# A sliding-window transformer layer on eight cores: one query tile's probabilities by row and turned by a DMA, and two pairs of PSUM banks that swap roles

**Profiler page.** The page is one execution under the profiler, slowest core; times in us unless marked ns, Lnnn a source line. Parts: engine busy times, 40 slices in busy tenths (PEclk is TensorE's granted clock), DMA queues, the critical chain, the costliest instruction groups (busy, mean ns, idle before and its releaser), DMA issues.

```text
span 1562.2 us, 40216 instructions; the slowest of 8 cores (1559.3 to 1562.2 us)
## 1 busy us (share of the span) xinstructions
PE 1542.1 (99%) x17624; PEld 934.1 (60%) x17624; DVE 926.1 (59%) x1569; ACT 683.5 (44%) x1002; POOL 393.1 (25%) x570
## 2 busy tenths in 40 slices
PE   7999999999999999999999999999999999999998
PEld 5677877878788888874444444444444444444443
DVE  4778999999999887744553353453452543542323
ACT  4576677777778866662232131231231221321211
POOL 2344555556555666760000000000000000000000
PEclk9999999999999999999999999999999999999999
DMA  9644445454454646778534143234342251332002
GB/s 198 129 117 93 92 102 114 108 105 114 100 121 86 141 93 89 113 151 270 175 116 123 67 135 108 84 119 106 98 128 87 96 148 61 115 94 81 27 22 74
DMA packets 137534, 171.75 MB, mean 110 GB/s; under 512 B 70160, under 2 KB 103184, under 8 KB 135056
## 3 DMA queue, kind: packets, MB, share of 16 engines
q1 hardware_dynamic: 127536, 141.90, 32.3%
q0 software_dynamic: 9824, 27.27, 11.2%
HBM read 126.15 MB, written 58.72 MB: 118 GB/s over the span
## 4 chain that ended last, share of the span: by engine, by line
PE 98%; DMA 1%; DVE 0%; ACT 0%; issue 0%; SPq 0%; POOL 0%; ACTq 0%; POOLq 0%
PE ps L878 27%; PE ps L850 26%; PE ps L832 21%; PE ps L801 8%; PE ps L763 5%; PE ps L751 5%; PE ps L712 4%; PE ps L868 1%; DMA wq_sb<-wq 1%; PE ps L819 0%; DMA x_sb<-x 0%; PE ps L724 0%; DVE neg_sb L961 0%; PE ps L736 0%; PE ps L780 0%
## 5 line engine op out<-in xcount | busy, mean ns | idle before, releaser
L850 PE MATMUL ps<-x2T_sb,w_sb 128*128 128x512 bf16 x1888 | 408.8, 379 | 0.0
L1099 ACT ACTIVATE pT_sb<-ps 128x1024 bf16<-128x1024 f32 x320 | 327.4, 1023 | 169.1 <-PE ps L763 165.2
L1188 POOL TENSOR_TENSOR pT_sb<-pT_sb,masks_sb 128x512 bf16<-128x512 bf16 (+1 forms) x320 | 308.0, 963 | 228.4 <-ACT pT_sb L1099 227.5
L961 DVE TENSOR_REDUCE neg_sb<-ps 128x2 f32<-128x1024 f32 (+2 forms) x256 | 305.8, 1195 | 60.1 <-PE ps L712 57.4
L850 PEld LDWEIGHTS ps<-x2T_sb,w_sb 128*128 128x128 bf16 x1888 | 184.7, 98 | 222.5
L832 PE MATMUL ps<-wv_sb,xnT_sb 64*128 64x512 bf16 x1088 | 278.0, 376 | 0.8 <-ACT qT_sb L1125 0.4
L832 PE MATMUL ps<-xnT_sb,wk_sb 64*128 64x512 bf16 (+1 forms) x1104 | 278.2, 367 | 0.0
L832 PE MATMUL ps<-xnT_sb,wq_sb 64*128 64x512 bf16 (+1 forms) x1104 | 270.6, 354 | 0.0
L878 PE MATMUL ps<-w2a_sb,hb_sb 128*128 128x512 bf16 x992 | 219.2, 379 | 0.0
L801 PE MATMUL ps<-v_sb,pT_sb 64*128 64x65 bf16 x4944 | 201.2, 190 | 0.4 <-issue 0.4
L801 PEld LDWEIGHTS ps<-v_sb,pT_sb 64*128 64x128 bf16 x4944 | 183.8, 94 | 28.0 <-issue 12.7
(11 more groups left out here) (105 smaller groups left out, 1678.0 us busy)
## 6 DMA issues: line engine op xcount, KB each, us to landing
x_sb<-x SPq DMA_DIRECT2D x62, 512.0 KB, 4.7
ctx<-cx_sb SPq DMA_DIRECT2D x64, 256.0 KB, 2.9
xo_sb<-x SPq DMA_DIRECT2D x32, 512.0 KB, 3.9
o<-f_sb SPq DMA_DIRECT2D x31, 512.0 KB, 2.9
cl_sb<-ctx SPq DMA_DIRECT2D x28, 512.0 KB, 4.1
x<-x_sb SPq DMA_DIRECT2D x28, 512.0 KB, 5.0
w2b<-w POOLq DMA_DIRECT2D x64, 128.0 KB, 3.3
w_sb<-w POOLq DMA_DIRECT2D x32, 256.0 KB, 5.4
```

Of the source, the lines that this page charges most:

```text
L850: mm = pe.matmul(ps_h[n % 4], w1[:, ci * 1024 + e8 * 128:ci * 1024 + e8 * 128 + 128], x2T[:, e8 * 512:e8 * 512 + 512], start=(e8 == 0), st ...
L961: v.reduce_max(nb[:, 2 * p:2 * p + 2], ps_S.rearrange("p (h k) -> p h k", h=2)[:, :, 0:n], axis=AX, negate=True)._wait_ge(s_S, pair_no(u, ...
L1099: a.activation(pT[u % 2][:, 1024 * p:1024 * p + 1024], ps_T, ACT.Exp)._wait_ge(s_T, pair_no(u, p)).then_inc(s_ex, 1)
L1188: g.tensor_tensor(part, part, mask, op=ALU.mult)._wait_ge(s_ex, pair_no(u, p)).then_inc(s_mk, 1)
```

**Old kernel.**

| | before |
|---|---|
| median of 3 timed runs | 1564.55 us |
| the profiled execution | 1563.99 us |
| its span on the slowest core | 1562.2 us (all cores 1559.3 to 1562.2) |
| TensorE busy | 1542.1 us (99%) |
| VectorE busy | 926.1 us (59%) |
| ScalarE busy | 683.5 us (44%) |
| GpSimd busy | 393.1 us (25%) |
| mean granted TensorE clock | 0.998 |
| matmuls of the selection matrix (L751) | 2560, busy 144.5 us |
| matmuls of the scores with keys on partitions (L763) | 992, busy 140.4 us |
| a transpose of a 128x1024 tile by DMA, issue to landing | 4.0 us (median of 28) |

**Reference program.**

```python
def _L0_attn_ref(hidden_states, Wq, bq, Wk, bk, Wv, bv):
    ...
    q = split_heads((hidden_states @ Wq.T + bq) * scale)
    k = split_heads(hidden_states @ Wk.T + bk)
    v = split_heads(hidden_states @ Wv.T + bv)
    # inside the window: band |i - j| <= 256
    scores = jnp.einsum('bhcqd,bhckd->bhcqk', qc, kc)
    scores = jnp.where(valid[None, None], scores, -jnp.inf)
    probs = jax.nn.softmax(scores, axis=-1)
    out = jnp.einsum('bhcqk,bhckd->bhcqd', probs, vc)
    ...
x = x + _layernorm(_L0_attn_ref(_layernorm(x, axis=-1), ...), axis=-1)
x = x + _layernorm(_L0_ffn_ref(_layernorm(x, axis=-1), ...), axis=-1)   # relu(x W1 + b1) W2 + b2
```

**Patch.** Each unit's scores with keys on the partitions now take four fills of a bank pair, 16 blocks of 128x128 for each head where there were 20. Four of the fourth query tile's five key blocks (the four that its own fill with queries on the partitions holds) are exponentiated by row, straight from PSUM, with the maximum as bias, masked where needed, and turned by one DMA transpose for both heads into the place in `pT` where the fifth fill stood. The fill order of "S" is turned so that this tile's scores come last and stay in the banks until then. The two bank pairs swap roles with each unit: the second computation of unit u uses the pair that held the first of unit u + 1. The list of work is built from times on one line with fractions of a slot, and not slot by slot. The bias b2 now shares its place with the new tiles and is loaded after the last transpose. Cut to its core:

```diff
-PAIR_OF = {3: 0, 4: 1, 2: 2, 7: 2, 0: 3, 5: 3, 1: 4, 6: 4}
-PAIR_TILES = {0: (3,), 1: (4,), 2: (2, 7), 3: (0, 5), 4: (1, 6)}
-MASKED = {0: (384, 512, 0), 1: (0, 128, 128), 2: (256, 512, 0), 3: (0, 256, 0), 4: (128, 384, 0)}
-
-
-def q_range(t):
-    return max(0, t - 4), min(3, t)
+BLOCKS = (((2, 0), (2, 1), (2, 2), (0, 0)), ((3, 0), (3, 1), (3, 2), (6, 2)), ((7, 3), (4, 0), (4, 1), (4, 2)),
+          ((1, 0), (1, 1), (5, 1), (5, 2)))
+RUNS = ([(2, 0, 3, 0), (0, 0, 1, 3)], [(3, 0, 3, 0), (6, 2, 1, 3)], [(7, 3, 1, 0), (4, 0, 3, 1)], [(1, 0, 2, 0), (5, 1, 2, 2)])
+MASKED = {0: (256, 512, 0), 1: (384, 512, 256), 2: (0, 256, 256), 3: (128, 384, 128)}
+PLACE = {block: (p, i) for p, blocks in enumerate(BLOCKS) for i, block in enumerate(blocks)}
+PLACE.update({(3 + i, 3): (4, i) for i in range(4)})
...
-        at_a, at_b = 1, pairs // 2
+        at_a, at_b = 5, pairs // 2 + 2
...
+def scores_at(u, p):
+    if u <= STEADY:
+        return 5 * u - 8 + p
+    if u == STEADY + 1:
+        return 5 * u - 9 + p + (0.83, 0.67, 0.5, 0.33, 0)[p]
+    return 5 * u - 9 + p + (0.165, 0.33, 0.21, 0.11, 0)[p]
+
+
+def turned_at(u, p):
+    if u == NU - 1:
+        return 5 * u + (1.6, 2.5, 3.4, 4.3)[p]
+    if u < STEADY - 1:
+        return 5 * u + (2.7, 3.6, 4.5, 5.4)[p]
+    if u == STEADY - 1:
+        return 5 * u + (2.5, 3.4, 4.3, 5.15)[p]
+    return 5 * u + (2.331, 3.211, 4.111, 5.001)[p]
...
+    line = [(at, 1 + lane, item) for at, lane, item in timed]
+    for u in range(NU):
+        for p in range(5):
+            line += [(scores_at(u, p), 0, ("S", u, p)), (scores_at(u, p) + 0.08, 3, ("M", u, p))]
+        line.append((scores_at(u, 4) + 0.85, 3, ("R", u)))
+        for p in range(4):
+            line += [(turned_at(u, p), 0, ("T", u, p)), (turned_at(u, p) + 0.08, 3, ("X", u, p))]
+        line.append(((ends["vh", u - 2, 0] + 0.15) if u >= 2 else ends["mh", u] + 0.1, 4, ("mc", u)))
+        if u < NU - 1:
+            for hd in range(2):
+                line.append((ends["vh", u, hd] + 0.1, 4, ("cx", u, hd)))
+        line.append((ends["vh", u - 2, 1] + 0.2 if u >= 2 else scores_at(u, 4) + 1.6, 5, ("pd", u)))
+    for k, name in enumerate(STREAM[:-3]):
+        line.append((ends["h", k] + 0.1, 5, ("ev", name)))
...
-    ps_S = ps[:, 0:1024]
-    ps_T = ps[:, 1024:2048]
+    ps_A = [ps[:, 0:1024], ps[:, 1024:2048]]
...
+                    if u >= 3:
+                        pe.wait_ge(s_ex, turned_no(u - 3, 3))
+                if p > 0:
+                    skip = first_key(g, p - 1) - (p - 1)
+                    work = [(4 * g + p - 1, run) for run in ring_runs(4 * g + p - 1 + skip, 4 - skip)]
...
-                        mm = pe.matmul(ps_S[:, 512 * hd + col:512 * hd + col + n],
+                        mm = pe.matmul(ps_A[u % 2][:, 512 * hd + col:512 * hd + col + n],
...
                 hold(s_mc, u + 1)
-                for qi in range(4):
+                if p == 0 and u + 1 < NU:
+                    pe.wait_ge(s_row, u + 2)
+                for i, (_, qi) in enumerate(BLOCKS[p]):
                     for hd in range(2):
                         rows = slice(64 * hd, 64 * hd + 64)
-                        mm = pe.matmul(ps_T[:, 512 * hd + 128 * qi:512 * hd + 128 * qi + 128],
+                        mm = pe.matmul(ps_A[(u + 1) % 2][:, 512 * hd + 128 * i:512 * hd + 128 * i + 128],
                                        sel[rows, 128 * qi:128 * qi + 128], mT[u % 2][rows, :],
-                                       start=(qi == 0), stop=False)
-                        if qi == 0 and hd == 0 and pair_no(u, p) > 1:
-                            mm._wait_ge(s_ex, pair_no(u, p) - 1)
-                tiles = [t for t in PAIR_TILES[p] if 4 * g + t >= FIRST]
-                for t in tiles:
-                    a, b = q_range(t)
+                                       start=(i == 0), stop=False)
+                        if i == 0 and hd == 0 and (p > 0 or u + 1 == NU):
+                            mm._wait_ge(s_ex, turned_no(u, p) - 1 if p > 0 else turned_no(u - 2, 3))
+                runs = [run for run in RUNS[p] if 4 * g + run[0] >= FIRST]
+                for t, a, m, i in runs:
                     ks = (j * RING + (4 * g + t) % RING) * 128
                     qs = (j * RING + (4 * g + a) % RING) * 128
                     for hd in range(2):
                         rows = slice(64 * hd, 64 * hd + 64)
-                        mm = pe.matmul(ps_T[:, 512 * hd + 128 * a:512 * hd + 128 * (b + 1)],
-                                       kT[rows, ks:ks + 128], qT[rows, qs:qs + 128 * (b + 1 - a)],
-                                       start=False, stop=(t == tiles[-1]))
+                        mm = pe.matmul(ps_A[(u + 1) % 2][:, 512 * hd + 128 * i:512 * hd + 128 * (i + m)],
+                                       kT[rows, ks:ks + 128], qT[rows, qs:qs + 128 * m],
+                                       start=False, stop=(t == runs[-1][0]))
                 mm.then_inc(s_T, 1)
...
+                        pe.wait_ge(s_pd[u % 2], 16 * (u // 2 + 1))
...
+            elif kind == "X":
                 u, p = it[1], it[2]
                 if p == 0 and u >= 2:
                     a.wait_ge(s_PV, 2 * (u - 1))
-                a.activation(pT[u % 2][:, 1024 * p:1024 * p + 1024], ps_T, ACT.Exp)._wait_ge(
-                    s_T, pair_no(u, p)).then_inc(s_ex, 1)
+                a.activation(pT[u % 2][:, 1024 * p:1024 * p + 1024], ps_A[(u + 1) % 2], ACT.Exp)._wait_ge(
+                    s_T, turned_no(u, p)).then_inc(s_ex, 1)
+            elif kind == "R":
+                u = it[1]
+                if u >= 2:
+                    a.wait_ge(s_pd[u % 2], 16 * (u // 2))
+                for hd in range(2):
+                    half = slice(512 * hd, 512 * hd + 512)
+                    at = 24 * (u % 2) + 22 + hd
+                    row = a.activation(pd[u % 2][:, half], ps_A[u % 2][:, half], ACT.Exp,
+                                       bias=neg[:, at:at + 1])._wait_ge(s_neg, u + 1)
+                row.then_inc(s_row, 1)
...
+            if it[0] == "R":
+                u = it[1]
+                part = pd[u % 2][:].rearrange("p (h k) -> p h k", h=2)[:, :, 0:128]
+                mask = masks[:].rearrange("p (h q) -> p h q", h=2)[:, :, 256:384]
+                g.tensor_tensor(part, part, mask, op=ALU.mult)._wait_ge(s_row, u + 1).then_inc(s_rm, 1)
...
-                if t == 11:
-                    sp.dma_start(b2[:], b2_d[:, :]).then_inc(s_b2, 16)
...
+            elif kind == "pd":
+                u = it[1]
+                if u >= 2:
+                    sp.wait_ge(s_PV, 2 * (u - 1))
+                sp.dma_start_transpose(pT[u % 2][:, 4096:5120].rearrange("p (c t) -> p c t", c=8), pd[u % 2][:])._wait_ge(
+                    s_rm, u + 1).then_inc(s_pd[u % 2], 16)
...
+        for i in range(2):
+            sp.wait_ge(s_pd[i], 16 * (NU // 2))
+        sp.dma_start(b2[:], b2_d[:, :]).then_inc(s_b2, 16)
```

More of the change, by code:

```diff
@@ L214, in fill @@
 def fill():
-    where, ends = {}, {}
+    timed, ends = [], {}
     k0 = 0
@@ L221, in fill @@
         total = max(sum(cost for cost, _ in seq) for seq in full)
-        timed = []
         for lane, seq in enumerate(full):
@@ L226, in fill @@
                 if item:
-                    timed.append((at, lane, item))
+                    timed.append((s0 + min(slots - 0.01, at * slots / total), lane, item))
+                    if item[0] in ("h", "mh") or item[0] == "vh" and item[3:] == (3, 7):
+                        ends[item[:3] if item[0] == "vh" else item[:2]] = timed[-1][0]
                 at += cost
[L229 to L234, removed]
+    return timed, ends
+def scores_at(u, p):
[12 more added lines that the diff above has]
+    return 5 * u + (2.331, 3.211, 4.111, 5.001)[p]
 CAST_FIRST = (0, 2, 1, 3, 4, 6, 7, 5)
@@ L247, in slot_order @@
     first, last = -8, 5 * NU
[L248 to L258, removed]
+    timed, ends = fill()
+    extra = {s: [] for s in range(first, last + 2)}
+    line = [(at, 1 + lane, item) for at, lane, item in timed]
[12 more added lines that the diff above has]
+        line.append((ends["h", k] + 0.1, 5, ("ev", name)))
     def batch(s, t):
@@ L315, in slot_order @@
         extra[s].append(("w2l", piece))
[L316 to L344, removed]
+    for s in range(first, last + 2):
+        line += [(s + 0.5, 6, item) for item in extra[s]]
+    order = [item for _, _, item in sorted(line, key=lambda x: x[:2])]
     tail = [("h", i // 8, i % 8, 0) for i in range(8 * len(STREAM) - 8 - LAG, 8 * len(STREAM) - 8)]
@@ L407, in build_program @@
     b2_d = nc.dram_tensor("b2", [128, E], F32, kind="ExternalInput")
-    masks_d = nc.dram_tensor("masks", [128, 512], BF16, kind="ExternalInput")
+    masks_d = nc.dram_tensor("masks", [128, 1024], BF16, kind="ExternalInput")
     sel_d = nc.dram_tensor("sel", [128, 512], BF16, kind="ExternalInput")
@@ L426, in build_program @@
     ident = place("ident_sb", [128, 128], BF16)
```

(54 more changed lines are left out.)

**Forecast.** TensorE was taken to bound the kernel where the change acts. Saved matmuls of 28 us, less 5 us lost to VectorE and 2 us at the start and end, gave 21 us gained: 1543 us, range 1533 to 1557.

**Effect.** Change in run time: +2.6%.

| | before | after |
|---|---|---|
| ratio of the times, with its 95% interval | 1 | 1.0259 (1.0243 to 1.0275), slower |
| lowest timed run | 1564.2 us | 1602.0 us |
| span of the slowest core in the profile | 1562.2 us | 1600.9 us |
| TensorE busy | 1542.1 us (99%) | 1534.0 us (96%) |
| a unit, mean of units 10 to 40 | 9.84 us | 10.45 us |

Ratios are formed from runs in which no die was at a lower clock, which leaves out one of six runs before (1792 us) and two of six after (1845 us). The length of a unit is read from the one copy of the turned maxima that VectorE makes in each unit (line 971 before, line 978 after), from the starts of the 11th and the 41st.

A forecast was written before the change was run, and what follows sets the result against it.

The forecast's parts named there:

- TensorE bounds the kernel where the change acts: Between 160 and 610 us TensorE is busy in all 450 us, and the chain of waits runs through its matmuls alone.
- The saved matmuls: On TensorE, a fifth of the selection matmuls and of the scores with keys on partitions goes: 28 us, 0.44 us a unit.
- VectorE loses some 0.15 us a unit of it: In 31 steady units TensorE's fills wait for the maxima of a nearly full VectorE: 0.15 us a unit, 5 us lost.
- Nothing that is added elsewhere matters: Outside TensorE, row exponentials, one mask and a transpose landing in some 4 us fit; DMA at 46 to 74% takes it.
- The strongest way to the other side: Bank pairs serving two stages: one late result delays the next unit, 0.8 us a unit, 51 us lost, 1588 us.

**Why the prediction was wrong.**

Forecast was a gain of 21 us, to 1543 us, with 10 in 100 for a change by over 2% down and 4 in 100 for one up. Measured was a loss of 2.59%, about 40 us. The step that failed is the one on VectorE: that its waits would take 0.15 us of each unit's gain. Beside it the new order of GpSimd's work was priced at nothing.

**The main cause.** The new list puts, in GpSimd's queue, the split of a later unit's maxima (two small operations on 128x8 numbers) ahead of the last mask of the unit whose products with V come next. The mask then waits for VectorE's last maximum, TensorE's products wait for the mask (33.2 us in 52 waits, where there was no such wait), and VectorE's next operations wait for the products. That ring takes 10.4 to 10.6 us at VectorE's load, and a unit of the old kernel took 9.8 us. Both halves are needed, and both were shown. With the row maxima over half of the keys alone, and the order as it is, the wait fell to 0.9 us and a unit to 9.64 us on a core at full clock. With the order alone put into the old kernel, TensorE waited 43.5 us for the mask and the time was 1620.7 us. With the order alone mended in the changed kernel, the wait fell to 0.2 us and the ratio from 1.0259 to 1.0177. With the small minimum of 16 numbers also rewritten, so that GpSimd's mask no longer blocks it, it fell to 1.0093, which is 26 of the 40 us. None of the other 14 us arose in the units 10 to 40; half of them arose in the last six units, and their cause was not isolated.

**TensorE bounds the kernel where the change acts, and all that is taken from its matmuls comes off the chain.** True before the change: it was busy in 450 of 450 us. As a forecast for after it failed. With GpSimd's order mended and the small minimum no longer blocked, TensorE is busy 148.4 of 150 us, yet a unit still takes 9.84 us, the same as before: fewer matmuls fill the same time.

**The saved matmuls: 28 us, 0.44 us a unit.** The selection matmuls went from 144.5 to 103.3 us busy, so the work was left out. But the term was larger than what a unit gained in any run: with VectorE's load cut to 72%, a unit took 9.64 and 9.67 us in the two kernels tried, for 9.84 us before, that is 0.17 to 0.20 us. Where the other 0.24 us or more stay was not isolated. Part are single stalls: most units of these runs take 9.5 us against 9.8 us, and some 10 to 11 us.

**VectorE loses some 0.15 us a unit of it, 5 us in all.** This is the step that failed, and its reason was near. Forecast was a unit shorter by 0.29 us (0.44 less 0.15); measured was one longer by 0.61 us (10.45 for 9.84). The text had VectorE at 9.18 us of work in a unit to be cut to 9.34 us, and priced the coming stall by the gap that was left. It took VectorE's load as a buffer that is merely thin. What counted is how long the in-order lists make a result wait: VectorE works 6.5 us without a gap from the products' end to the maximum that the split needs. The plain lack of room on VectorE was there as well, and it too was more than 0.15 us: with the order mended and the minimum unblocked, and VectorE at 94%, a unit was no shorter than before (1.0093); with the order mended and the maxima halved, where that minimum was not blocked either, it was 0.17 us shorter (1.0002).

**Nothing that is added elsewhere matters.** The transposes cost the units nothing: with a plain copy for them the period was 10.46 us against 10.45 us. What is added does cost at one place. In the second unit a transpose landed only after 17 us, behind four loads of x at the same queue; the next exponential by row waited for it and TensorE for that, 5.3 us. Most of that is the place in the queue and not the turning: the plain copy landed after 13.9 us there, and TensorE waited 3.9 us. Late, at 661 us, after 20 us with the DMA engines at 91%, TensorE stood still for 3.7 us just before its next products with V and matmuls with the FFN's weights; what it waited for there is not named by the trace, and no run settles it.

**The strongest way to the other side**, that one late maximum stops TensorE and the delay passes on, at 0.8 us a unit, with 1588 us, was near what happened, but by another path. It had the delay pass through the two bank pairs that swap roles. It passed through GpSimd's list: in the old kernel, with no swapped pairs, the order alone cost 56 us. A unit became 0.6 us longer and not 0.36 us longer (0.8 less 0.44). An end over 2% up had been given 4 chances in 100. The times of the list were in the diff to be read: GpSimd's split of unit u + 1 at 5u + 0.08, the last mask of unit u - 1 at 5u + 0.081, the first product with V near 5u + 1.8, where in the old list that mask stood a full slot ahead of the split.

**What to carry to other kernels.**

Where one engine is at 100% and its neighbour at 94%, price a saving on the first by the second: a unit cannot become shorter than the neighbour's work and its waits, here 9.2 us of work in 9.84. When a change reorders in-order queues, write down for each engine what stands ahead of the operation that the bottleneck waits for, and what that one waits for; an operation that is ready behind one that is not costs as much as a slow one. And after mending an order, read again the durations of small operations: one that grew from 0.17 to 0.93 us took half of the repair away.

**What the runs showed of the hardware.**

- A VectorE operation on 16 numbers took as long as the rest of a GpSimd operation that ran beside it: 0.93 us in the mean of 29, 0.17 us when it reads one operand in place of two (mean of 30). Beside the same masks, the maxima, which read PSUM, kept their 1.2 us.
- TensorE's granted clock fell after single stalls. In the changed kernel it was busy 2.05 us of the five from 60 us on, at a clock of 1.00; in the next five the clock was 0.56 in the mean and then 0.76; within them it was 0.50, the level of 1.2 GHz, from 66 to 72 us. By an estimate from the last two rows, 2.65 us of matmuls at 0.50 and 5 us at 0.76 are 1.3 and 1.2 us longer than at 1.00, the level of 2.4 GHz, so that the stall of 5.3 us costs 2.5 us on top of itself. After the late stall of 3.7 us the clock was 0.66 in the mean from 665 to 670 us, and 1.00 from 670 us on. Rows (start:end, length, busy PE, PEld, DVE, ACT, POOL, clock, DMA share, GB/s) of the changed kernel:

```profile
60.00:65.00 5.00, 2.05 (x29) 1.51 (x29) 3.02 (x5) 0.00 (x0) 0.00 (x0) 1.00 1.45 202
65.00:70.00 5.00, 2.65 (x39) 2.04 (x39) 0.40 (x1) 2.85 (x5) 1.25 (x2) 0.56 0.13 27
70.00:75.00 5.00, 5.00 (x88) 4.45 (x88) 3.02 (x7) 1.99 (x3) 1.24 (x2) 0.76 0.02 5
```

- With the maxima halved alone, four of eight cores (2, 3, 6 and 7) had a granted clock of 0.81 from 80 to 230 us, which made the units of core 2 11.1 us long for 9.5 us; the spans of the four are 22 us longer in the mean (1582.8 against 1560.7 us). Core 2 of that run:

```profile
100.00:150.00 50.00, 50.00 (x762) 36.84 (x759) 28.13 (x63) 27.70 (x38) 19.19 (x25) 0.81 0.41 81
```

Why those cores is open.
